# Loading batch 0's x as two halves, one on each DMA queue, ahead of the weights

### What is the reference?

```python
def first(x, f_w, f_b, g_w, g_b, h_w, h_b, o_w, o_b):
    norm = (x - mean(x)) / sqrt(var(x) + 1e-5)          # over the 256 positions
    F = conv1x1(norm, f_w, f_b).reshape(B, C, HW).transpose(0, 2, 1)
    G = conv1x1(norm, g_w, g_b).reshape(B, C, HW)
    attention = softmax(F @ G)
    H = conv1x1(x, h_w, h_b).reshape(B, C, HW)
    out = einsum('bcn,bmn->bcm', H, attention)
    return conv1x1(out, o_w, o_b) + x

def second(x, Wq, Wk, Wv, Wout, bout):                  # 8 heads of 16
    q, k = (concat(x, features) @ W for W in (Wq, Wk))
    o = softmax(q @ k.T / 4) @ (x @ Wv)                 # per head
    return o @ Wout + bout + x
```

### What was edited?

The load of batch 0's x is cut into two DMAs of positions 0 to 127 and 128 to 255, 64 KB each, in rows of 512 bytes where they were 1 KB. The first half stays at the head of SyncE's queue, the second goes to the head of ScalarE's queue, before the two first weight loads. Both add 16 to the same semaphore, so those that wait for batch 0's x wait for 32. `HALF` is 128. The loads of the other batches and the order of everything else stay.

```diff
+X_LOADS = (2, 1, 1, 1)
@@ block.sync
-            for b in range(B):
+            sp.dma_start(x_sb[:, 0, 0:HALF], x[0][:, 0:HALF]).then_inc(x_in[0], 16)
+            for b in range(1, B):
                 sp.dma_start(x_sb[:, b, :], x[b]).then_inc(x_in[b], 16)
@@ block.scalar
+            act.dma_start(x_sb[:, 0, HALF:], x[0][:, HALF:]).then_inc(x_in[0], 16)
             act.dma_start(wf[:, 0:2 * C + BIASES], w_first[:, 0:2 * C + BIASES]).then_inc(fg_in, 16)
             act.dma_start(wf[:, 2 * C + BIASES:], w_first[:, 2 * C + BIASES:]).then_inc(ho_in, 16)
@@ norm_stats(b), block.vector
-                dve.wait_ge(x_in[b], 16)
+                dve.wait_ge(x_in[b], 16 * X_LOADS[b])
@@ values(two), block.tensor
-                    pe.wait_ge(x_in[b], 16)
+                    pe.wait_ge(x_in[b], 16 * X_LOADS[b])
```

### What did one profiled run look like?

The page is one execution under the profiler, slowest core; times in us unless marked ns, Lnnn a source line. Parts: engine busy times, 40 slices in busy tenths (PEclk is TensorE's granted clock), DMA queues, the critical chain, the costliest instruction groups (busy, mean ns, idle before and its releaser), DMA issues.

```text
span 59.5 us, 1260 instructions
## 1 busy us (share of the span) xinstructions
PE 53.7 (90%) x432; PEld 36.1 (61%) x432; DVE 45.9 (77%) x112; ACT 34.3 (58%) x66; POOL 23.8 (40%) x45
## 2 busy tenths in 40 slices
PE   3997999999999999879999999996999999999620
PEld 1336688767768988558855784843573556456300
DVE  0066798998998689998999989994888768468740
ACT  0810564830335778374289986769594995998300
POOL 6107030072201699995789870202002040373520
PEclk9999999999999999999999999999999999999997
DMA  0698700000036443595381366530000000002033
GB/s 0 167 338 302 242 12 0 0 0 0 0 113 175 129 108 113 118 264 146 90 216 55 94 173 145 133 85 6 0 3 0 3 11 3 0 0 79 31 125 119
DMA packets 7463, 5.35 MB, mean 90 GB/s; under 512 B 850, under 2 KB 7058, under 8 KB 7458
## 3 DMA queue, kind: packets, MB, share of 16 engines
q1 hardware_dynamic: 5266, 3.12, 18.8%
q10 hardware_dynamic: 1968, 1.58, 8.6%
q0 software_dynamic: 224, 0.59, 3.5%
HBM read 1.58 MB, written 0.52 MB: 35 GB/s over the span
## 4 chain that ended last, share of the span: by engine, by line
PE 72%; DMA 11%; DVE 6%; ACT 2%; issue 2%; SPq 1%; DVEq 0%
PE psum L892 11%; PE psum L922 9%; PE psum L958 9%; DMA stack<-qk_part 6%; PE psum L827 6%; PE psum L800 6%; PE psum L869 5%; DMA x_sb<-x 5%; PE psum L789 4%; PE psum L878 3%; PE psum L816 3%; PE psum L782 3%; PE psum L791 3%; PE psum L903 2%; PE psum L991 2%
## 5 line engine op out<-in xcount | busy, mean ns | idle before, releaser
L583 DVE TENSOR_REDUCE neg_max<-psum 128x2 f32<-128x512 f32 x32 | 20.4, 684 | 2.8 <-PE psum L892 2.6
L424 ACT ACTIVATE probs<-psum 128x1024 f32<-128x1024 f32 x14 | 14.2, 1019 | 1.8 <-PE psum L922 1.3
L892 PE MATMUL psum<-stack 96*128 96x256 bf16 x64 | 10.7, 274 | 0.9 <-DMA stack<-qk_part 0.5
L922 PE MATMUL psum<-stack 98*128 98x256 bf16 x64 | 9.3, 273 | 0.0
L958 PE MATMUL psum<-probs,v_sb 128*32 128x256 f32 x112 | 8.2, 386 | 0.0
L892 PEld LDWEIGHTS psum<-stack 96*128 96x128 bf16 x64 | 5.4, 97 | 4.4 <-DVE neg_max L583 1.2
L922 PEld LDWEIGHTS psum<-stack 98*128 98x128 bf16 x64 | 5.8, 97 | 2.6 <-issue 1.9
L337 POOL TENSOR_TENSOR rstd<-var_eps,neg_half 128x1 f32<-128x1 f32 x4 | 2.3, 587 | 8.7 <-DVE var_eps L512 8.7
L270 POOL CAST max_part<-neg_max 128x8 bf16<-128x8 f32 x7 | 1.4, 197 | 8.7 <-DVE neg_max L583 8.6
L983 PE MATMUL psum<-warm 128*128 128x512 bf16 x10 | 3.8, 562 | 0.9 <-DVE warm L660 0.9
L341 POOL TENSOR_TENSOR o_norm_T<-o_T,sum_rec 128x256 f32<-128x256 f32 x3 | 1.9, 644 | 5.9 <-DVE sum_rec L594 5.9
(11 more groups left out here) (93 smaller groups left out, 96.1 us busy)
## 6 DMA issues: line engine op xcount, KB each, us to landing
stack<-qk_part SPq DMA_DIRECT2D x11, 128.0 KB, 2.5
x_sb<-x SPq DMA_DIRECT2D x4, 128.0 KB, 3.6
stack<-qk_part POOLq DMA_DIRECT2D x4, 128.0 KB, 2.6
out<-out_sb SPq DMA_DIRECT2D x4, 128.0 KB, 1.7
stack<-qk_part SPq DMA_DIRECT2D x7, 64.0 KB, 2.1
ws<-w_second ACTq DMA_DIRECT2D x1, 384.0 KB, 5.8
stack<-qk_part ACTq DMA_DIRECT2D x3, 128.0 KB, 2.5
we<-w_emb ACTq DMA_DIRECT2D x1, 256.0 KB, 4.8
```

Of the source, the lines that this page charges most:

```text
L424: act.activation(probs[:, b % 2, c // TILES, c % TILES, :, :].rearrange("p j s -> p (j s)"), bank(at, 2).rearrange("p k n -> p (k n)"), AC ...
L583: dve.tensor_reduce(neg_max2[:, b, t, h:h + 2], bank(SCORE[n]).rearrange("p (h s) -> p h s", h=2), axis=AX.X, op=ALU.max, negate=True).the ...
L892: last = pe.matmul(bank(SCORE[n])[:, i * S:(i + 1) * S], q_stack[0:STACK, b, h + i, t * P:(t + 1) * P], k_stack[0:STACK, b, h + i, :], sta ...
L922: last = pe.matmul(bank(at + j // 2)[:, (j % 2) * S:(j % 2 + 1) * S], k_stack[0:STACK + SHIFT, b, head, t * P:(t + 1) * P], q_stack[0:STAC ...
```

### How long did it take before?

| | before |
|---|---|
| measured, median of 3 | 61.07 us (60.75 to 61.43) |
| the profiled execution's own time | 61.3 us |
| its span | 59.5 us |
| mean granted TensorE clock | 0.993 |
| TensorE matmul, busy | 53.7 us (90%) |
| VectorE, busy | 45.9 us (77%) |
| ScalarE, busy | 34.3 us (58%) |
| GpSimd, busy | 23.8 us (40%) |
| chain that ended last, TensorE's share | 72% |
| the same, DMA's share | 11% |

### Faster or slower?

The edit cost 1.4% of the run time.

| | before | after |
|---|---|---|
| median of 4 runs | 61.25 us (60.75 to 62.28) | 61.84 us (61.44 to 62.06) |
| ratio to before | | 1.0137, 95% interval 1.0075 to 1.0199 |
| median in a second, longer comparison | 61.32 us (29 runs, 60.60 to 62.35) | 61.44 us (12 runs, 60.67 to 61.84) |
| ratio there | | 0.9998, 95% interval 0.9944 to 1.0053 |
| span of the profiled execution | 59.5 us | 59.6 us |

The first comparison, against which the forecast is set, has the change slower by 0.7% to 2.0%. The second, with more runs, has no difference beyond its interval of about half a per cent to either side.

What follows compares the result with a forecast made beforehand. Bound: the chain from first load to first projection. x[0] 0.25 to 0.4 us earlier against weights 0.3 to 0.45 us later gave a gain or loss of 0.1 us; taken as a 0.1 us gain: 60.97 us, within 60.5 to 61.6.

Steps and rivals of the forecast that it cites:

- how late the weights come: Product of the weights ahead of the first projection on TensorE: ends 0.3 to 0.45 us later, at 5.4 to 5.55 us.
- counter-case: Head of the kernel: issue and 512-byte rows delay the second weight load 0.8 us, projection at 5.9 us, time 61.5 us.
- baseline of 61.07 us: Whole kernel: the time before the change, from which a gain of 0.1 us gave the forecast 60.97 us.
- `xn` follows x[0]: Batch 0's statistics and xn come earlier by as much as x[0], 0.25 to 0.4 us; xn ends near 5.05, not 5.39.
- batch 1's x comes sooner: Loads at the head: batch 1's x also arrives earlier, the reason given for choosing a small gain of 0.1 us.
- The place: Chain from first load to first projection, at 5.44 us before; a shift of that projection reaches the end nearly whole.

### Why was the forecast wrong?

The forecast was 60.97 us (60.5 to 61.6), no change to speak of, because x[0] a little earlier and the weights a little later should cancel at the first projection. The timed comparison gave 61.84 us, 1.4% slower, outside of the range.

**The main cause that the runs show: the weights are pushed back, and not the halves.** In the first pair of traces the first projection starts at 5.67 us for 5.44. TensorE first takes the product of the second pair of weights, and their load landed at 5.09 us where it had landed at 4.38 (1.18 + 3.2). When the changed kernel was kept but the product made not to need that load, the projection started at 5.18 us. When x[0] stayed whole and only a 64 KB load was put ahead of the weights, the projection was late too, 5.58 us. That explains 0.23 us of delay at the head, and not the whole 1.4%. It also does not act in every execution: in two further traces with this head the product was held by the warming matmuls, which ran until 5.36 us, and the projection started at 5.83 and 5.70 us; the load had landed before that, at 5.05 and 4.84 us. With the head of the kernel before and the same slow warming it started at 5.56 us.

**The term that failed: how late the weights come.** The forecast put it at 0.3 to 0.45 us. In the first pair it was 0.71 us: 0.47 for the issue that now stands ahead (the load is issued at 1.65 us, not 1.18) and 0.24 for a longer way to landing (3.44 us for 3.2). In four more executions with the weights pushed back the load was issued at 1.64 or 1.65 us and landed at 4.84 to 5.05 us, where a second execution of the old head has it issued at 1.16 us and landed at 4.26. So the issue's part is steady, and the longer way (3.2 to 3.44 us for 3.1 to 3.2) is 0 to 0.3 us. The forecast had named both parts and then gave them together no more than the issue alone takes. With both weight loads merged into one, which takes the issue back and leaves the bytes, the weights were there at 4.57 us: the issue is the greater part. The forecast's own counter-case, a delay of 0.8 us, the projection at 5.9 us and 61.5 us in all, was nearer to what came than its main case. Yet this term alone does not leave the range: the forecast's baseline of 61.07 us and 0.23 us more make 61.3 us. The rest of the measured 61.84 us, some 0.5 us, is open.

**A step that failed without deciding the time: `xn` follows x[0].** The forecast let `xn` end by as much earlier as x[0] landed. In the first pair x[0]'s statistics did start 0.60 us earlier (2.85 for 3.45 us), more than the 0.25 to 0.4 us forecast, but `xn` only 0.12 us (4.85 for 4.97), since VectorE takes batch 1's statistics first and they stood waiting for their own x until 4.10 us. The forecast said that batch 1's x comes sooner and read a gain in it; it was the next thing to wait for. Its landing also varies: in five executions with the halves `xn` started at 4.56 to 5.09 us.

**What held.** The place: the first projection waits for the later of `xn` and the product of the weights, and what it is late is passed on. On the timelines of the first pair batch 2's first projection moves from 10.53 to 10.74 us, and the issue of the last load for which batch 3 waits (128 KB of `qk_part` into `stack`) from 37.49 to 37.76 us.

**How much of the 1.4% is the change.** 0.2 us at the head is 0.4% of 61 us. The first comparison says 0.7% to 2.0%. With 12 more runs of the changed kernel the ratio was 0.9998 (0.9944 to 1.0053). With that last load issued earlier in both kernels, which took the wait for it out of both traces, the change cost 0.17 us, uncertain by 0.23, though in those two traces the weights did not hold the product. No run shows a second cost of the change; four runs are few for a kernel whose times spread from 60.60 to 62.35 us with no change at all. That the rest of the first difference is scatter is the reading that fits, but it is only argued: the timed runs have no traces, and the ratios of the last pair would also bear a cost of some 0.4 us.

**Where the scatter comes from.** Two places are seen, both in kernels with and without the change. First, the warming matmuls of 512 columns. They begin every 0.43 us, 1.2 columns a nanosecond, which is the pace of the 1.2 GHz level, and the last of them go at the pace of the 2.4 GHz level in some executions and not in others. The timeline of the last weight loads of the warming matmuls, first before the change and then in a second execution of the changed kernel:

```profile
3.45 0.15 PEld L983 LDWEIGHTS psum<-warm 128*128 128x128 bf16 x1 [0.28 <-issue]
3.87 0.38 PEld L983 LDWEIGHTS psum<-warm 128*128 128x128 bf16 x2 [0.28 <-issue]
```

```profile
3.88 0.15 PEld L986 LDWEIGHTS psum<-warm 128*128 128x128 bf16 x1 [0.28 <-issue]
4.30 0.15 PEld L986 LDWEIGHTS psum<-warm 128*128 128x128 bf16 x1 [0.28 <-issue]
```

In the first, the ninth and tenth weight loads begin 0.28 us apart (the row spans both, 0.38 us, and the tenth took 0.10); in the second, 0.42 us (4.30 - 3.88). The warming ends at 4.57 to 5.36 us by the traces. In the one trace of the changed kernel where it ended early (4.57 us), the late weights held the product; where it ended at 5.36 us, they were hidden behind it. The Trainium skill, "TensorE: Matmul & The Clock Gate", section "What's actually happening", says that the point of the change of clock varies because it isn't tied to the kernel's start; that it varies the traces show, with these numbers.

Second, that last load for batch 3, which in five traces lands 3.65 to 4.12 us after its issue and makes TensorE wait 0.3 to 0.8 us. In three it lands within 2.5 us and costs nothing. What goes with this is a fetch of the program's own code: one packet of 16 KB, of the kind "instruction" in the DMA records, in the same stretch. In the five traces it begins at 38.63 to 39.06 us, while the load is moving, and takes 1.24 to 1.58 us. Right behind its end come eight packets of 1 KB, one every 0.11 us, and only then has the load landed. Eight KB is a sixteenth of 128 KB, so I read this as one of the 16 DMA engines giving its share of the load after the fetch. In the three traces without the wait the fetch begins at 39.82 to 40.33 us, with the load already there. The profiled executions of the five took 61.30 to 61.83 us, those of the three 60.40 to 60.89. What decides when the fetch comes is open, and no run moved it alone. Two of the three are the kernels with the load issued 0.7 us earlier, so there the gain may lie in the fetch and not in the order of the loads. Their times had a standard deviation of 0.30 and 0.33 us, for 0.51 without the move, through fewer times over 61.3 us (5 of 24 for 12 of 22).

The Trainium skill, "DMA: Bandwidth & Descriptors", section "Issuing engines are not separate DMA queues", says that DMAs from different issuing engines run on the same 16 DMA engines and interleave, so that a second issuer saves only the time of issuing. This case fits it: x[0] came earlier where the weights stood back for it. Its statistics started 0.46 us earlier with x[0] in one piece and 0.43 to 0.68 us earlier with halves on two queues (2.77 to 3.02 us for 3.45), and the weights paid.

### What carries over to other kernels?

A load moved to the head of a queue pushes back all that stands behind it by a whole issue (0.47 us here) and by up to 0.3 us more for its bytes; look for which of those is waited for soonest in the consumer's own fixed order, here a product that needed weights before the first use of x. On the consumer's side, follow the freed time through each in-order stream to the next thing waited for: in the first pair of traces 0.60 us at x was 0.12 us at `xn` and less than nothing at TensorE. Where an effect of 0.2 us is timed against a scatter of 0.5 us, take traces of several executions: one pair showed the weights holding the product, and two more executions of the same head showed the warming matmuls holding it.

### What was not expected of the hardware?

- x[0] of 128 KB in one load was usable 0.46 us sooner (statistics at 2.99 us for 3.45) when the first weight load on the other queue was issued one issue later, behind 64 KB of another load.
- The same ten warming matmuls ended anywhere from 4.57 us (the changed kernel) to 5.36 us (a second execution of it), while the granted clock of the stretch is 1.00 in both; the pace of the weight loads is what shows the level. The windows of both (stretch, us, busy time of PE, PEld, DVE, ACT and POOL, clock, DMA share, GB/s):

```profile
0.00:5.40 5.40, 3.83 (x11) 1.44 (x12) 1.90 (x8) 1.49 (x2) 2.13 (x8) 1.00 0.60 182
```

```profile
0.00:5.40 5.40, 4.49 (x11) 1.58 (x12) 1.81 (x8) 1.49 (x2) 1.89 (x8) 1.00 0.61 176
```

- A 128 KB load issued at 37.5 to 37.9 us landed 3.65 to 4.12 us later, with a median of 2.5 us for its kind in the same profile. The DMA view of the kernel before from 36.9 to 41.5 us has its traffic in slices of 0.115 us, over at about 39.4 us but for a trickle to 40.7 us (seven slices, 72 GB/s in sum, 8 KB), and the fetch of code, 1.8% of 16 engines' time over 4.6 us, which is 1.3 us on one. It began at 38.63 us and ended at 39.92, where the trickle begins:

```profile
GB/s 178 236 236 205 183 169 191 249 272 107 40 5 0 0 0 178 151 151 240 294 161 36 0 0 0 0 9 9 9 9 18 9 9 0 0 0 0 36 0 0
q8 instruction: 1, 0.02, 1.8%
```
